# Opening, last group and tail of a decoder layer on eight cores: tokens turned with the identity, the last gate earlier, weight sums on GpSimd, the cross product in halves

## The edit

The row scales of the opening are applied by VectorE together with the centring, and TensorE turns the result with a transpose against the identity; ScalarE's two diagonal matrices go. 46 warm-up products stand before it in place of 36, and 8 in place of 12 after it. The first B weights are loaded ahead of the step-size weights, and ScalarE splits them before it evicts the turned tokens. In the last group, ScalarE's tanh of the gate comes in slot 3 and VectorE's product with it in slot 4, in place of slot 4 and the slot after the last. The weights of the feed-forward step are added up over their four row tiles by GpSimd, in slots 2 to 4 of group 6, so that one product of each kind is left for TensorE in place of four. In the tail the levels are made, turned and kept in two halves of 256 columns, the column part is taken ahead of the join, and the addition of it to the sum goes from VectorE to GpSimd.

```diff
...
 WARM_UP = 44
-FIRST_WARM_UP = 36
-SECOND_WARM_UP = 12
+FIRST_WARM_UP = 46
+SECOND_WARM_UP = 8
...
+            sp.dma_start(bc_raw[:, 0, 0], w_bc[0, :, 0]).then_inc(bc_in[0], 16)
             sp.dma_start(wdt[:], w_dt).then_inc(wdt_in, 16)
-            sp.dma_start(bc_raw[:, 0, 0], w_bc[0, :, 0]).then_inc(bc_in[0], 16)
...
+            def weight_sums(k):
+
+                if k == 1:
+                    pool.wait_ge(ffn_in, 48)
+                else:
+                    pool.wait_ge(*pool_sums.until(f"z{k - 1}"))
+                for name, to, w in (("up", up_sum, wup), ("z", z_sum, wz)):
+                    so_far = w[:, 0, :] if k == 1 else to[:]
+                    pool_sums.did(nc.gpsimd.tensor_tensor(to[:], so_far, w[:, k, :], ALU.add), f"{name}{k}")
...
+                if g == LAST - 1 and i > 1:
+                    weight_sums(i - 1)
...
+                if n == 0:
+                    pool.wait_ge(*vec_tail.until("col"))
+                    pool.wait_ge(*act_tail.until("acc"))
+                    pool_tail.did(nc.gpsimd.tensor_tensor(acc[:], acc[:], col[:], ALU.add), "acc_col")
...
-            act.wait_ge(*pool_pre.until("ident"))
-            for b in range(2):
-                act.wait_ge(*pool_pre.until(f"scale{b}"))
-                act_pre.did(nc.scalar.activation(rms_diag[:, b, :], ident[:], ACT.Copy, scale=rms[:, b:b + 1]),
-                            f"diag{b}")
...
+            high_parts(0)
             act.wait_ge(small_in, 16)
             act.wait_ge(*pe_pre.until("turn_h0"))
             for k in range(2):
                 act_pre.did(nc.scalar.activation(h_f[:, k, :], ps_t[0][:, k * WIN:(k + 1) * WIN], ACT.Copy,
                                                  scale=nw[:, k:k + 1]), f"hf{k}")
-            high_parts(0)
...
-                if i == (4 if g == LAST else 3) and has(g) and g:
+                if i == 3 and 0 < g < LAST:
                     tanh_gate(g)
                 if i == 3 and has(g) and g:
                     decay(g)
+                if i == 3 and g == LAST:
+                    tanh_gate(g)
...
-            act_tail.did(nc.scalar.activation(n_t[:], ps_p[0][0:OWN, :], ACT.Relu, scale=aff[:, 0:1],
-                                              bias=aff[:, 1:2]), "affine")
-            act.wait_ge(*pe_tail.until("lvl1_turned"))
-            act_tail.did(nc.scalar.activation(lvl1_t[:].rearrange("d k t -> d (k t)"), ps_t[0][:, 0:KT * OWN],
-                                              ACT.Identity, bias=unround[:, 0:1]), "lvl1_kept")
+            for j in range(2):
+                c = slice(j * HALF, (j + 1) * HALF)
+                act_tail.did(nc.scalar.activation(n_t[:, c], ps_p[0][0:OWN, c], ACT.Relu, scale=aff[:, 0:1],
+                                                  bias=aff[:, 1:2]), f"affine{j}")
+            for j in range(2):
+                act.wait_ge(*pe_tail.until(f"lvl1_turned{j}"))
+                act_tail.did(nc.scalar.activation(lvl1_t[:, 2 * j:2 * j + 2].rearrange("d k t -> d (k t)"),
+                                                  ps_t[j][:, 0:2 * OWN], ACT.Identity, bias=unround[:, 0:1]),
+                             f"lvl1_kept{j}")
...
-                pe.wait_ge(*vec_pre.until(f"xc{b}"))
-                pe.wait_ge(*act_pre.until(f"diag{b}"))
+                pe.wait_ge(*vec_pre.until(f"hs{b}"))
                 for k in range(KT):
                     at = (k % 2) * WIN + b * P
-                    ins = nc.tensor.matmul(ps_t[k // 2][:, at:at + P], xc[:, b, k * P:(k + 1) * P], rms_diag[:, b, :],
-                                           start=True, stop=True)
+                    ins = nc.tensor.transpose(ps_t[k // 2][:, at:at + P], hs[:, b, k * P:(k + 1) * P], ident[:])
...
-                keep_warm(ps_g, SECOND_WARM_UP)
                 pe.wait_ge(dead_row_in, 16)
                 pe.wait_ge(*pool_pre.until("minus_row"))
                 nc.tensor.matmul(ps_o[:, 0:WIN], minus_row[:], dead_row[:], start=True, stop=False)
+                keep_warm(ps_g, SECOND_WARM_UP)
                 pe.wait_ge(wdt_in, 16)
-                pe.wait_ge(*act_pre.until("hf1"))
-                pe.wait_ge(*vec_pre.until("hf3"))
-                for k in range(KT):
+                for k, steps in ((0, act_pre), (2, vec_pre), (1, act_pre), (3, vec_pre)):
+                    pe.wait_ge(*steps.until(f"hf{k}"))
                     ins = nc.tensor.matmul(ps_o[:, 0:WIN], wdt[:, k * P:(k + 1) * P], h_f[:, k, :],
-                                           start=False, stop=(k == KT - 1))
+                                           start=False, stop=(k == 3))
...
+            def sum_weights():
+                pe.wait_ge(*pool_sums.until("z3"))
+                pe_tail.did(nc.tensor.matmul(ps_d[:, P:P + NZ], one_row[:, 0:P], z_sum[:], start=True, stop=True),
+                            "w_sums")
+                pe_tail.did(nc.tensor.matmul(ps_o[0:OWN, :], one_row[:, 0:OWN], up_sum[:], start=True, stop=True),
+                            "up_sums")
...
-            sum_small()
-            for k in range(KT - 1):
-                sum_up(k)
-            pe.wait_ge(*vec_tail.until("lvl1"))
-            for k in range(KT):
-                ins = nc.tensor.transpose(ps_t[0][:, k * OWN:(k + 1) * OWN], n_t[:, k * P:(k + 1) * P],
-                                          ident[0:OWN, 0:OWN])
-            pe_tail.did(ins, "lvl1_turned")
-            pe.wait_ge(*act_tail.until("lvl1_kept"))
-            for k in range(KT):
-                ins = nc.tensor.matmul(ps_t[1][0:OWN, 0:1], lvl1_t[:, k, :], ones_bf[:, 0:1], start=(k == 0),
-                                       stop=(k == KT - 1))
-            pe_tail.did(ins, "row")
-            for k in range(KT):
-                ins = nc.tensor.matmul(ps_g[0:OWN, :], lvl1_t[:, k, :], lvl2[:, k, :], start=(k == 0),
-                                       stop=(k == KT - 1))
+            sum_weights()
+            for j in range(2):
+                pe.wait_ge(*vec_tail.until(f"lvl1{j}"))
+                for k in (2 * j, 2 * j + 1):
+                    ins = nc.tensor.transpose(ps_t[j][:, (k % 2) * OWN:(k % 2 + 1) * OWN], n_t[:, k * P:(k + 1) * P],
+                                              ident[0:OWN, 0:OWN])
+                pe_tail.did(ins, f"lvl1_turned{j}")
+            for j in range(2):
+                pe.wait_ge(*act_tail.until(f"lvl1_kept{j}"))
+                for k in (2 * j, 2 * j + 1):
+                    row = nc.tensor.matmul(ps_s[0:OWN, 0:1], lvl1_t[:, k, :], ones_bf[:, 0:1], start=(k == 0),
+                                           stop=(k == KT - 1))
+                if j:
+                    pe_tail.did(row, "row")
+                for k in (2 * j, 2 * j + 1):
+                    ins = nc.tensor.matmul(ps_g[0:OWN, :], lvl1_t[:, k, :], lvl2[:, k, :], start=(k == 0),
+                                           stop=(k == KT - 1))
             pe_tail.did(ins, "x")
-            pe_tail.did(sum_up(KT - 1), "up_sums")
...
+            vec_pre.did(nc.vector.tensor_scalar_add(var_e[:], mv[:, 1, 1:2], EPS), "var")
             for b in range(2):
-                vec_pre.did(nc.vector.tensor_scalar(xc[:, b, :], xt[:, b, :], mv[:, b, 0:1], None, ALU.subtract),
-                            f"xc{b}")
-            vec_pre.did(nc.vector.tensor_scalar_add(var_e[:], mv[:, 1, 1:2], EPS), "var")
+                after(pool_pre, f"scale{b}")
+                vec_pre.did(nc.vector.tensor_scalar(hs[:, b, :], xt[:, b, :], mv[:, b, 0:1], rms[:, b:b + 1],
+                                                    ALU.subtract, ALU.mult), f"hs{b}")
...
+                        silu_gate(g)
                     elif has(g) and g:
...
-                        silu_gate(c)
...
+            column_part()
             after(pe_tail, "joined")
...
-            column_part()
-            after(act_tail, "affine")
-            tail(nc.vector.tensor_scalar(n_t[:], n_t[:], ROUND, ROUND + 255.0, ALU.add, ALU.min), "lvl1")
+            for j, c in enumerate((slice(0, HALF), slice(HALF, D_MODEL))):
+                after(act_tail, f"affine{j}")
+                tail(nc.vector.tensor_scalar(n_t[:, c], n_t[:, c], ROUND, ROUND + 255.0, ALU.add, ALU.min), f"lvl1{j}")
...
-            after(vec_tail, "col")
-            after(act_tail, "acc")
-            tail(nc.vector.tensor_tensor(acc[:], acc[:], col[:], ALU.add), "acc_col")
             after(pe_tail, "row")
-            tail(nc.vector.tensor_scalar(rsum[:], ps_t[1][0:OWN, 0:1], s12[0:OWN, 2:3], None, ALU.mult), "rsum")
+            tail(nc.vector.tensor_scalar(rsum[:], ps_s[0:OWN, 0:1], s12[0:OWN, 2:3], None, ALU.mult), "rsum")
             after(vec_tail, "rsum")
+            after(pool_tail, "acc_col")
...
```

More of the change, by code:

```diff
@@ L138, in decoder_program @@
         ln = put("ln", [P, 2, D_MODEL])
-        xc = put("xc", [P, 2, D_MODEL])
-        rms_diag = put("rms_diag", [P, 2, P])
+        hs = put("hs", [P, 2, D_MODEL])
         wdt = put("wdt", [P, D_MODEL])
@@ L188, in decoder_program @@
```

(31 more changed lines are left out.)

## What the kernel has to compute

```python
x = x + _L0_attn_ref(_layernorm(x, axis=-1), ...)   # RMS norm, in_proj (512 -> 8192 gate + 10240 + 128),
                                                    # causal conv of 4 taps, silu, state-space scan in chunks,
                                                    # y * silu(gate), group RMS norm, out_proj (8192 -> 512)
x = x + _L0_xattn_ref(_layernorm(x, axis=-1), ctx_4096, ...)
    # q1 = fake_quant(x1), q2 = fake_quant(x2), each (clip(round(x / s + z), 0, 255) - z) * s; q1 @ q2
x = x + _L0_ffn_ref(_layernorm(x, axis=-1), ...)
    # x @ W_up.T + the low-rank delta of the expert with the highest logit
```

## Where the time went without the edit

| What | Before |
|---|---|
| Time, median of 3 runs (lowest to highest) | 257.26 us (256.72 to 258.47) |
| Profiled execution, its own time | 256.05 us |
| Its span on the slowest core, core 1 (all cores) | 254.3 us (251.5 to 254.3) |
| Mean granted TensorE clock, by core | 0.996 to 1.000 |
| PE busy | 244.0 us, 96% of the span |
| VectorE, ScalarE, GpSimd busy | 199.9, 136.2, 136.4 us |
| Share of PE in the chain that ended last | 86% |
| DMA moved | 60.18 MB, mean 237 GB/s |

### One profiled run, no edit

How to read it: one execution, slowest core, us unless ns; L and a number is a source line. 1 busy time by engine, 2 the same in 40 slices (tenths; PEclk the granted TensorE clock), 3 DMA queues, 4 the chain that set the end, 5 groups by cost and what they waited for, 6 DMA issues and landing times.

```text
span 254.3 us, 5445 instructions; the slowest of 8 cores (251.5 to 254.3 us)
## 1 busy us (share of the span) xinstructions
PE 244.0 (96%) x1939; PEld 182.5 (72%) x1939; DVE 199.9 (79%) x515; ACT 136.2 (54%) x286; POOL 136.4 (54%) x139
## 2 busy tenths in 40 slices
PE   4899999999999999999999999999999999997994
PEld 4878897869688768957695968696887689653432
DVE  1579999898959885997599778979598859977372
ACT  2366877476445773487446744775456634631030
POOL 6357647772874467464739284728644674440100
PEclk9999999999999999999999999999999999999999
DMA  5999998999998799859999999499968280043000
GB/s 146 281 329 290 323 340 272 350 308 315 344 341 277 268 275 311 276 154 346 252 304 320 338 301 295 133 296 318 289 216 250 10 320 4 0 135 115 0 0 23
DMA packets 17932, 60.18 MB, mean 237 GB/s; under 512 B 2513, under 2 KB 2898, under 8 KB 17650
## 3 DMA queue, kind: packets, MB, share of 16 engines
q1 hardware_dynamic: 17392, 59.26, 73.0%
q10 hardware_dynamic: 514, 0.57, 0.8%
HBM read 59.66 MB, written 0.16 MB: 235 GB/s over the span
## 4 chain that ended last, share of the span: by engine, by line
PE 86%; DVE 8%; DMA 2%; ACT 2%; issue 1%; DVEq 0%
PE ps_p L762 12%; PE ps_p L764 12%; PE ps_p L763 12%; PE ps_g L920 11%; PE ps_o L962 10%; PE ps_t L878 6%; PE ps_s L896 4%; PE ps_d L908 3%; DVE cacc L1173 3%; PE ps_p L807 2%; DMA xt<-in_x_win 2%; PE ps_t L855 2%; PE ps_t L780 1%; PE ps_o L977 1%; PE ps_t L930 1%; PE ps_g L962 1%
## 5 line engine op out<-in xcount | busy, mean ns | idle before, releaser
L474 POOL TENSOR_TENSOR w_lo<-hid_raw,w_hi 128x512 fp32r<-128x512 f32 x64 | 80.8, 1286 | 73.2 <-ACT w_hi L559 73.1
L1173 DVE SCALAR_TENSOR_TENSOR cacc<-ps_p,small,cacc 128x255 f32<-128x255 f32 (+2 forms) x240 | 92.3, 453 | 28.0 <-ACT cacc L594 27.2
L762 PE MATMUL ps_p<-h_hi,w_hi 128*128 128x256 f32 x288 | 85.0, 295 | 0.6 <-POOL w_lo L474 0.6
L764 PE MATMUL ps_p<-h_lo,w_hi 128*128 128x256 f32 x288 | 81.4, 282 | 0.0
L763 PE MATMUL ps_p<-h_hi,w_lo 128*128 128x256 f32 x288 | 81.3, 282 | 0.0
L594 ACT ACTIVATE cacc<-ps_p,small 128x256 f32<-128x256 f32 x80 | 39.2, 541 | 38.1 <-PE ps_p L764 38.1
L762 PEld LDWEIGHTS ps_p<-h_hi,w_hi 128*128 128x128 f32 x288 | 55.0, 191 | 2.3 <-DVE c_t L1187 0.8
L763 PEld LDWEIGHTS ps_p<-h_hi,w_lo 128*128 128x128 f32 x288 | 55.1, 191 | 0.0
L764 PEld LDWEIGHTS ps_p<-h_lo,w_hi 128*128 128x128 f32 x288 | 54.9, 191 | 0.0
L602 ACT ACTIVATE ps_p<-cacc 128x512 f32<-128x512 f32 (+1 forms) x40 | 22.8, 570 | 46.7 <-DVE cacc L1173 46.7
L559 ACT ACTIVATE w_hi<-hid_raw 128x512 fp32r<-128x512 f32 x64 | 36.7, 625 | 0.0
(11 more groups left out here) (198 smaller groups left out, 282.0 us busy)
## 6 DMA issues: line engine op xcount, KB each, us to landing
hid_raw<-in_w_hid SPq DMA_DIRECT2D x32, 512.0 KB, 11.3
gate_raw<-in_w_gate SPq DMA_DIRECT2D x32, 512.0 KB, 7.9
wo_raw<-in_w_out SPq DMA_DIRECT2D x32, 512.0 KB, 6.9
bc_raw<-in_w_bc SPq DMA_DIRECT2D x7, 512.0 KB, 10.9
rows<-acs_rows SPq DMA_DIRECT2D x14, 128.0 KB, 10.0
ctx_raw<-in_ctx SPq DMA_DIRECT2D x1, 1024.0 KB, 16.0
wup<-in_w_up SPq DMA_DIRECT2D x1, 1024.0 KB, 11.7
bc_raw<-in_w_bc SPq DMA_DIRECT2D x2, 256.0 KB, 9.5
```

Of the source, the lines that this page charges most:

```text
L474: nc.gpsimd.tensor_tensor(w_lo[:, n % WRING, :], raw_of(n)[0], w_hi[:, n % WRING, :].bitcast(F32), ALU.subtract).then_inc(w_lo_made, 1)
L762: nc.tensor.matmul(dst, hi, h_hi[:, k, :], start=first, stop=False)
L764: return nc.tensor.matmul(dst, hi, h_lo[:, k, :], start=False, stop=last)
L1173: nc.vector.scalar_tensor_tensor(out=dst, in0=seen, scalar=conv_all[:, g, c, TAPS - 1 - j:TAPS - j], in1=dst, op0=ALU.mult, op1=ALU.add).t ...
```

## A guess before measuring

The middle was taken as bound by TensorE and left alone; opening 1.9, last group 0.05 and tail 0.7 sum to 2.65 us, from 257.26 to 254.6 us, with 8 chances in 10 for 252.8 to 256.8.

## Timing with the edit

Run time went up by 1.2%.

The changed kernel took 260.44 us (median of 4 runs, 258.47 to 262.45) against 256.99 us for the kernel before (4 runs, 255.56 to 258.47). The ratio is 1.0123, with a 95% interval of 1.0069 to 1.0177: slower by 1.2%, where 1% faster was forecast. Runs well above the fastest of their kernel, most of them with cores of one die at a lower clock, are left out of the ratios, here and in the experiments. The profiled execution took 262.3 us, with a span of 260.3 us on core 7 and 253.9 to 256.1 us on the seven others. The four runs fall into two pairs: 262.30 and 262.45 us, in which core 7 alone had a span of 260.3 and 260.5 us, and 258.47 and 258.59 us, in which no core was above 256.6 us. So the median of 260.44 us lies between two kinds of run, and both lie above the median of the kernel before.

The account below looks back on a forecast made before the run.

Parts of the forecast that it names:

- The weight sums cost nothing to remove: Tail: TensorE's weight sums of 2.72 us stand beside the norm and hold the turn back by only some 0.15 us.
- the strongest way to end slower: Idle TensorE falls to 1.2 GHz in the tail, costing 2 us or more, and DMA swallows the opening's gain: about 259 us.
- the other half of that way: Opening: full DMA queues swallow its gain.
- The addition moved to GpSimd was free: Tail: the prediction gave no cost for moving the column part's addition to GpSimd.
- Levels made, turned and kept in two halves bring 0.7 us: Tail: halves end the product 1.0 us sooner, but the row part then ends last; the sum's last step starts 0.7 us sooner.
- The opening brings 1.9 us: Opening: short transposes start the first projection near 12.9 us, about 2.2 us off the path, counted as 1.9 for nearly full DMA.
- The earlier gate of the last group brings 0 to 0.1 us: Last group: the chain leaves the old-state products just before the first half is summed, so the gate brings 0 to 0.1 us.
- GpSimd's sums in group 6 cost nothing there: Group 6: GpSimd's weight sums fall into its idle time.

Follow-up runs that it names:

- the two other profiles with the opening of before: Kernel before with GpSimd's weight sums alone, 260.44 us; and the changed kernel with TensorE kept busy, addition back on VectorE and the old opening, 261.53 us on another chip.
- both tail repairs: Changed kernel with 32 warm-up products behind the weight sums, 16 behind the cross product, and the column addition back on VectorE: 257.39 us, ratio 1.0022.
- the two repairs alone: Changed kernel with either 43 and 16 warm-up products in the tail (257.70 us, ratio 1.0039) or the column addition back on VectorE (ratio 1.0023).

## Review

### Why the prediction was wrong

The main cause of the slowdown is TensorE's clock in the tail. Three of every four products of the weight sums left the tail: 4.6 us of them (1.01, 2.72 and 0.86 us in the chain of the kernel before) became 1.4. They stood in waits for other engines and looked free to remove, but they were what kept the clock up: without them TensorE stood idle for 2.9 us ahead of the turn and for 1.2 us behind the cross product, and its granted clock fell to 0.50 on all eight cores. With GpSimd's weight sums as the only change, the kernel took 260.44 us, as much as the whole change, and the tail (from the join to VectorE's last instruction) 16.15 us against 12.42; with products of no use put into both waits of the changed kernel, the clock stayed at 1.00 and the tail fell from 16.54 to 13.16 us. Of the Trainium skill, "TensorE: Matmul & The Clock Gate", section "What's actually happening", says that the default state is throttled and activity releases the throttle; by that rule the fall is what lack of work brings, and the traces agree.

The terms of the prediction, one by one:

- **The weight sums cost nothing to remove (0.15 us gained): this is the step that failed.** The turn did start 0.11 us sooner after the join with them gone alone (4.62 us against 4.73 on core 1). But the fall of the clock had been put aside as the strongest way to end slower, priced at 2 us or more, with 0.06 for slower by over 1%. It happened on every core and cost 3.4 us, while the other half of that way, an opening that gains nothing because the DMA queues are full, did not come about: the first projection started 0.8 us sooner on the median core. Ahead of its last products the kernel before never left TensorE idle in the tail for more than 0.56 us, so its clock of 1.00 there was seen only under nearly steady work and gave no ground for a chance as low as 0.06.
- **The addition moved to GpSimd was free: wrong by 1.06 us.** It was not in the sum. It runs beside VectorE's 64x1 multiplication, on the path, which then takes 1.21 us in place of 0.15. With TensorE kept busy and the addition back on VectorE, where it takes 0.67 us off the path, the tail went from 13.16 to 12.10 us. The Trainium skill, "SBUF — State Buffer", section "SBUF: two separate sides", calls the port pair that VectorE and GpSimd share an exclusive lock: where VectorE's instruction has two inputs in SBUF and GpSimd's reads SBUF, as here, the one that starts first holds it for its whole instruction and the other blocks. The trace agrees: GpSimd's starts 0.06 us sooner, and VectorE's ends 0.02 us behind it.
- **Levels made, turned and kept in two halves bring 0.7 us: right in kind, half the size.** With the two faults repaired the tail was 0.32 us shorter than before, and this holds what the turn gained by the missing weight sums. Two affine halves take 1.02 us in place of 0.77, and the row sums wait behind half a product.
- **The opening brings 1.9 us: 0.8 us on the median core, and on the slowest anything from a gain to a loss of 1.9.** The first projection went from 13.1 to 12.3 us on the median core. The figures of before, a turn of 3.75 us and a projection at 14.99, were read from core 1, the slowest, and the only one of eight that ran its whole turn at half speed; on the others the turn took 2.04 to 2.96 us. That was no accident of one run: in the two other profiles with the opening of before the latest core shows such a turn too (projection at 15.1 and 15.4 us). What was overlooked is the same danger in the new opening. Where tokens come late, the short transposes leave TensorE idle and the clock stays at half until about 17 us. So the latest first projection started at 16.9 us in the changed kernel and at 16.4 with both tail repairs, but at 13.6 and 12.7 us in the profiles of the two repairs alone, where no core fell. On the cores that fell, the warm-ups, 46 in place of 36, ended only 0.3 to 0.5 us later than before (7.6 to 7.8 against 7.3 us): by their durations the last ones ran at the full clock. The scaled tokens also wait on VectorE for GpSimd's scales, which the centred ones did not.
- **The earlier gate of the last group brings 0 to 0.1 us: right.** The stretch from the last projection to the join is 15.35 us in both kernels on core 0.
- **GpSimd's sums in group 6 cost nothing there: right.** With them as the only change, the stretch from first projection to join took 223.60 us on the median core, as before.

The account closes for the spans of the cores. On the median core the tail grew by 4.12 us (3.38 clock, 1.06 VectorE held up, less 0.32 for the halves), the first projection came 0.83 us sooner, and the stretch between them grew by 0.19; that makes 3.48 us, and the median span of the eight cores went from 252.35 to 255.85 us. On the slowest core of each profiled execution the tail's 4.12 us and a first projection 1.89 us later make the 6.0 us between 254.3 and 260.3. That the measured medians differ by 3.45 us, as the median core does, is in part luck: two of the four runs of the change hold a core as slow as 260.3 us, and two hold none.

### What to carry to other kernels

Work that fills an engine's wait may be what holds TensorE's clock, so before such products are taken away, ask how long TensorE will then stand idle, and what everything behind it costs at half speed; products of no use kept the clock at no cost to the path here. Before work goes to GpSimd, look at which VectorE instruction runs beside it: a 64x1 multiplication on the path waited for the whole of a 64x512 addition off it. In a kernel whose slowest core sets the time, read the opening on every core and in several executions: the worst case of late data decides, and a change that helps the slowest core of before may make another one slower.

### What the runs showed of the hardware

- The clock fell in the tail on all eight cores in each of three kernels: with 2.92 us as the longest wait of TensorE there (the change), with 2.20 us (GpSimd's sums alone) and with 1.86 us followed by 1.20 us (the addition back on VectorE). The moment differed: in the changed kernel it came within the idle stretch on core 1, and on core 0 1.8 us behind it, when TensorE was at work again; with the addition back on VectorE it came on core 0 inside the second wait. With the fall the tail differed from core to core (15.62 to 17.19 us), while with the clock held all eight agree to 0.02 us.
- In the first microseconds the granted clock reads 1.00 although TensorE runs at half speed: the 36 warm-ups took 4.02 us, 0.11 us each, while 32 of the same products in the tail took 1.96 us, 0.06 each. The durations of products of one shape tell the clock there, not the column.
